# A gated MLP times a mixture of experts: operand rows kept tile by tile, expert loads moved forward, the threshold rounds reordered

## Chip, cores and metric

One NeuronCore of one Trainium2 chip runs the whole program. The metric is device time in microseconds, the median of several executions.

## The reference, cut to what matters

```python
xn = layernorm(x)                                   # 4*256 = 1024 rows of 512
s = silu(xn @ w_gate.T)                             # 1376 columns
s[the 688 smallest |s| of each row] = 0
s = (s * (xn @ w_up.T)) @ w_down.T                  # back to 512
scores = softmax(xn @ router_w + router_b) + router_bias        # 16 experts in 4 groups
gate = the 2 best experts out of the 2 best groups of each row
y = sum over experts: gate * ((silu(xn@w1+b1) * (xn@w2+b2)) @ w3 + b3)
z = (silu(xn@sw1+sb1) * (xn@sw2+sb2)) @ sw3 + sb3   # the shared expert, 256 wide
out = x + s * silu(y + z)
```

All is float32. In the gate, up, down and shared products each operand is split in a high and a low part, and a product is three matmuls (`product3`). The expert products are plain float32 matmuls.

## The kernel before, in words

The 1024 rows are 8 tiles of 128. TensorE (PE) goes through six stages in a fixed order. Each engine has its own instruction queue, written out by hand, and the queues are tied by semaphores; an instruction that waits holds back everything behind it on its engine.

1. Rows are normalised and transposed to `xnT_high` and `xnT_low`, laid out as [chunk of 512, all 1024 rows].
2. Gate product. Meanwhile VectorE (DVE) does the routing: each row's two experts, sorted into 16 full tiles of 128 slots (`slot_token`), with the expert of each tile in `tile_expert`.
3. Shared expert, first two products (`shared_psum`): the moving operand is a run of 512 rows of `xnT_high` or `xnT_low`.
4. Up product: 8 tiles of three column pieces in banks 0 to 5, one half of these for even tiles and the other for odd ones. PE may write tile t only when DVE has multiplied tile t-2 into `s` (`multiply_up`, semaphore `su_ready`).
5. Expert stage: 16 slot tiles in 8 pairs. A pair is two transposes of gathered rows (T), then, for each of its two tiles, the last product of the tile two back (Y, `project_y`) and the first two products of its own (H, `project_h`). ScalarE (ACT) copies the transposed rows (`copy_xgT`), applies silu (`silu_h`) and evicts y (`copy_y`); DVE multiplies (`mul_h`); SyncE (SP) loads weights and stores y (`serve_pair`, reading the expert's number with `expert_of`); GpSimd (POOL) gathers rows (`gather_tokens`). The rows have four buffers, `w12` two, `w3` two.
6. Down product of the 8 tiles, with the last product of the shared expert behind each tile (`shared_third`). It needs the down weights split in high (ACT) and low (seven chunks by POOL, four by DVE) parts (`wd_high_ready`, `wd_split`).

The threshold of the masked |s| is found by five rounds of counting, for tiles 0 to 3 and then, once these are masked and their magnitudes' space is free, for tiles 4 to 7. In a round DVE counts some tiles (`count`, `BY_DVE`), ACT the others (`count_tiles`), and DVE works out the next threshold (`narrow`), which both wait for. Then the eight largest counted values of each row are taken (`largest_counted`), the cut follows (`exact_threshold`, `check_cut`), the rows without a sure cut are summed over partitions (`sum_bad`, by POOL) and the mask is applied (`apply_mask`). In the second half a `multiply_up` comes behind each `narrow`. `general_search`, a slow fallback, reads the sum and skips itself here.

Several buffers share memory: `xg_more` (the rows' buffers 2 and 3) lies on `xnT_high`, and the down weights lie on the up weights. So `gather_tokens(2)` waits for the whole up product, since every tile has columns in every part of `xnT_high`. In `serve_pair` the order for slot tile j is: wait for Y of j-2, load `w3` of j, wait for H of j, load `w12` of j+2 (or only raise the semaphore, where the expert is the same), wait for the eviction of j-2, store it.

## Time and profile before

| | us |
|---|---|
| median of 3 runs (lowest, highest) | 323.52 (322.22, 324.37) |
| the profiled execution | 321.59 |
| its span, first to last instruction | 319.8 |
| PE busy in the span | 294.0 |
| DVE, ACT, POOL busy | 209.4, 131.5, 81.4 |

The profiled execution is 1.79 us longer than its span, and 1.93 us under the median. Durations in the rows are of this one execution. Times are counted from the start of the span.

### The profile page before, as it was taken

What the parts mean: (1) busy time and instruction counts of PE and PEld (TensorE: products, weight loads), DVE (VectorE), ACT (ScalarE), POOL (GpSimd) and SP (SyncE); (2) the same over time, 40 slices, a digit from 0 to 9 for tenths busy, and PEclk for the clock granted to TensorE, in tenths of its full rate; (3) what the DMA queues carried; (4) which work ended last, traced back from release to release, by engine and by line L of the source; (5) the groups of instructions that cost most, each with busy time, mean ns of one, the idle gap of its engine ahead of it and who ended that gap; (6) DMA issues with size and microseconds to landing.
All of it is one profiled execution on the core that took longest, in us unless ns stands there. A gap on an engine that the chain in (4) does not pass through costs nothing.

```text
span 319.8 us, 4355 instructions
## 1 busy us (share of the span) xinstructions
PE 294.0 (92%) x1480; PEld 244.4 (76%) x1480; DVE 209.4 (65%) x446; ACT 131.5 (41%) x210; POOL 81.4 (25%) x82
## 2 busy tenths in 40 slices
PE   0799999999999999589998889899799999999995
PEld 0699888887888888478888677688588888887883
DVE  4964388999899979899998915412746435522531
ACT  2566553796692105544413419454352202220200
POOL 5529000278201100000006413227535222022000
PEclk9999999999999999969999979999989999999999
DMA  7929950000900620000003998964845543324200
GB/s 235 373 82 321 398 203 2 1 1 3 335 20 0 181 88 1 0 2 0 0 2 90 313 321 259 360 231 161 243 157 160 167 131 92 107 67 129 68 33 33
DMA packets 22055, 42.95 MB, mean 134 GB/s; under 512 B 3185, under 2 KB 5281, under 8 KB 22034
## 3 DMA queue, kind: packets, MB, share of 16 engines
q1 hardware_dynamic: 18898, 34.25, 31.1%
q0 software_dynamic: 3136, 8.43, 8.9%
q8 instruction: 11, 0.18, 0.2%
q14 instruction: 10, 0.08, 0.1%
HBM read 30.07 MB, written 12.61 MB: 133 GB/s over the span
## 4 chain that ended last, share of the span: by engine, by line
PE 68%; DVE 15%; DMA 8%; issue 3%; SPq 2%; ACT 2%; POOL 1%; DVEq 0%; ACTq 0%
PE bank L1135 18%; PE bank L1137 18%; PE bank L1136 18%; PE bank L1235 5%; DMA w<-expert_w 5%; PE bank L1244 3%; PE bank L1279 3%; DVE top L914 2%; DVE work L913 2%; DVE w_low L1002 2%; DVE work L874 2%; DVE s L977 2%; PE bank L1145 1%; DMA s<-x 1%; DMA xg_more<-xn_rows,slot_token 1%
## 5 line engine op out<-in xcount | busy, mean ns | idle before, releaser
L1135 PE MATMUL bank<-w_high,xnT_high 128*128 128x512 f32 (+2 forms) x192 | 73.1, 381 | 4.7 <-DVE s L996 4.6
L1136 PE MATMUL bank<-w_low,xnT_high 128*128 128x512 f32 (+2 forms) x192 | 72.8, 379 | 0.0
L1137 PE MATMUL bank<-w_high,xnT_low 128*128 128x512 f32 (+2 forms) x192 | 72.6, 378 | 0.0
L1135 PEld LDWEIGHTS bank<-w_high,xnT_high 128*128 128x128 f32 x192 | 37.0, 193 | 11.2 <-DVE s L996 4.9
L1136 PEld LDWEIGHTS bank<-w_low,xnT_high 128*128 128x128 f32 x192 | 37.0, 193 | 5.8
L1137 PEld LDWEIGHTS bank<-w_high,xnT_low 128*128 128x128 f32 x192 | 36.9, 192 | 5.7
L1235 PEld LDWEIGHTS bank<-xgT,w 128*128 128x128 f32 x256 | 32.1, 199 | 8.5 <-issue 7.0
L542 ACT ACTIVATE act_junk<-mag_rows,cur 128x1376 bf16<-128x1376 f32 x20 | 28.8, 1442 | 19.2 <-DVE cur L907 14.1
L1135 PE MATMUL bank<-w_high,sdT_high 128*128 128x512 f32 (+1 forms) x88 | 35.2, 400 | 0.0
L1137 PE MATMUL bank<-w_high,sdT_low 128*128 128x512 f32 (+1 forms) x88 | 34.8, 396 | 0.0
L1136 PE MATMUL bank<-w_low,sdT_high 128*128 128x512 f32 (+1 forms) x88 | 34.6, 393 | 0.0
L1235 PE MATMUL bank<-xgT,w 128*128 128x128 f32 x256 | 32.8, 284 | 0.8 <-DMA w<-expert_w 0.4
L874 DVE TENSOR_SCALAR_CACHE_REDUCE work<-mag_rows,cur 128x1376 bf16<-128x1376 f32 x20 | 32.9, 1644 | 0.5
L1113 DVE TENSOR_TENSOR y_sb<-mix_g,bank 128x512 f32<-128x512 f32 x8 | 5.5, 688 | 40.7 <-PE bank L1137 40.0
L459 POOL DMA_INDIRECT xg_more<-xn_rows,slot_token x8 | 9.5, 1193 | 66.0 <-PE bank L1137 50.9
L444 POOL DMA_INDIRECT slot_token_dram<-token_no,list_at x16 | 17.0, 1063 | 33.5 <-issue 33.5
L1051 DVE SCALAR_TENSOR_TENSOR hT<-bank,tile_b,sil 128x128 f32<-128x128 f32 x16 | 5.6, 350 | 28.4 <-ACT sil L644 27.6
L1244 PE MATMUL bank<-w,hT 128*128 128x512 f32 x32 | 17.5, 629 | 6.0 <-DMA w<-expert_w 6.0
L687 ACT ACTIVATE sdT_high<-bank 128x512 fp32r<-128x512 f32 (+1 forms) x24 | 11.7, 561 | 26.0 <-PE bank L1279 26.0
L1136 PEld LDWEIGHTS bank<-w_low,sdT_high 128*128 128x128 f32 (+1 forms) x88 | 16.7, 190 | 4.0
L1137 PEld LDWEIGHTS bank<-w_high,sdT_low 128*128 128x128 f32 (+1 forms) x88 | 16.5, 188 | 4.1
L1135 PEld LDWEIGHTS bank<-w_high,sdT_high 128*128 128x128 f32 (+1 forms) x88 | 16.7, 190 | 3.8
(204 smaller groups left out, 472.9 us busy)
## 6 DMA issues: line engine op xcount, KB each, us to landing
slot_y<-y_sb SPq DMA_DIRECT2D x1, 4096.0 KB, 17.9
w<-expert_w SPq DMA_DIRECT2D x16, 256.0 KB, 3.8
slot_y<-y_sb SPq DMA_DIRECT2D x16, 256.0 KB, 3.2
w<-expert_w SPq DMA_DIRECT2D x6, 512.0 KB, 5.0
s<-w_gate_t SPq DMA_DIRECT2D x2, 1024.0 KB, 10.8
xn_rows<-mag_rows SPq DMA_DIRECT2D x1, 2048.0 KB, 8.6
w_raw<-w_up_t SPq DMA_DIRECT2D x2, 1024.0 KB, 7.1
w_raw<-w_down_t SPq DMA_DIRECT2D x2, 1024.0 KB, 7.6
```

The source lines that it names most:

```text
L444: pool.indirect_dma_start(out=slot_token_dram, out_offset=bass.IndirectOffsetOnAxis(ap=list_at[k][:, t:t + 1], axis=0), in_=token_no[:, t: ...
L459: pool.indirect_dma_start(out=xg_slots[j % 4], out_offset=None, in_=xn_rows, in_offset=bass.IndirectOffsetOnAxis(ap=slot_token[:, j:j + 1] ...
L542: nc.scalar.activation(act_junk[:], mag[:, i, :], ACT.Sign, bias=cur[h][:, 0, i:i + 1], scale=-1.0, accum_out=signs[h][:, i:i + 1]).then_i ...
L687: nc.scalar.activation(sdT_high[:, t % 2, 4 * q * P:(4 * q + n) * P], bank[q][:, 0:n * P], ACT.Copy).then_inc(S["sdT_high_ready"], 1)
L874: step(V.tensor_scalar(junk, mag[:, i, :], cur[h][:, 0, i:i + 1], None, ALU.is_le, ALU.add, accum_out=counted[h][:, i:i + 1]))
L913: step(V.scalar_tensor_tensor(work[:], mag[:, i, :], low[h][:, 0, i:i + 1], mag[:, i, :], ALU.is_le, ALU.mult))
L1135: TE.matmul(dst, stat_high, mov_high, start=first, stop=False)
L1136: TE.matmul(dst, stat_high, mov_low, start=False, stop=False)
L1137: return TE.matmul(dst, stat_low, mov_high, start=False, stop=last)
L1235: ins = TE.matmul(bank[2 + b][:, m * P:(m + 1) * P], w12[:, b, (m * HC + k) * M:(m * HC + k + 1) * M], xgT[:, b, k * P:(k + 1) * P], start ...
L1244: TE.matmul(bank[4 + b][:], hT[:, b, :], w3[:, b, 0:H], start=True, stop=True).then_inc(S["y_psum"], 1)
L1279: ins = TE.transpose(bank[q][0:b - a, (k % 4) * P:(k % 4 + 1) * P], s[:, t, a:b], ident[:])
```

## The change

- `xnT_high` and `xnT_low` become [tile, chunk, 128], so each tile is one run of memory. `xg_more` now covers tiles 0 and 1 of `xnT_high`: `gather_tokens(2)` waits for two up tiles in place of eight. A further pair of `w12` buffers (`w12_more`) covers tiles 0 to 3 of `xnT_low` and is loaded behind the fourth up tile. The shared products read 512 rows as four runs of 128.
- `w12` has four buffers, loaded four tiles ahead. `w3` is loaded only where the expert differs from the one two tiles back. Loads past the last slot tile are left out. For this, `serve_pair` is unrolled and reads one expert number more for each tile.
- All four down loads are issued at the end of the up product (the first two) and behind the second H (the others); their high parts are made by ACT chunk by chunk in pairs 3 to 7 (the eleventh behind the first `product_high`), their low parts by DVE from slot tile 9 on; POOL makes none. The first down tile waits chunk by chunk.
- The second half's rounds: DVE counts one tile, ACT three. `multiply_up(1)` moves behind the first `check_cut`, `multiply_up(2)` ahead of `search_start(1)`, and the others stand between `count` and `narrow`. All four `largest_counted` of the second half come in the expert stage.
- `sum_bad` becomes a matmul with a matrix of ones on PE, behind the first piece of up tile 2 and behind expert pair 2.

```diff
-    BY_DVE = (2, 2)
+    BY_DVE = (2, 1)
...
             [("xg_more", [P, 2, H], F32)], [("sdT_high", [P, 2, IC * P], F32R), ("mix_g", [P, 2, H], F32)],
-            [("xnT_high", [P, HC, T], F32R)])
-        sdT_low, x_end, xnT_low = overlay([("sdT_low", [P, 2, IC * P], F32R), ("x_end", [P, 2, H], F32)],
-                                          [("xnT_low", [P, HC, T], F32R)])
+            [("xnT_high", [P, NT, HC, P], F32R)])
+        w12_more, sdT_low, x_end, xnT_low = overlay([("w12_more", [P, 2, W12], F32)],
+                                          [("sdT_low", [P, 2, IC * P], F32R), ("x_end", [P, 2, H], F32)],
+                                          [("xnT_low", [P, NT, HC, P], F32R)])
         mix, g = mix_g[:, 0, :], mix_g[:, 1, :]
...
+            def load_w3(j, b, there=None):
+                e = expert_of(j)
+                def load():
+                    sp.dma_start(w3[:, b, :], expert_w3[bass.ds(e * P, P), :]).then_inc(w3_loaded[b], 16)
+                if there is None:
+                    load()
+                else:
+                    with sp.If(e == there):
+                        sp.sem_inc(w3_loaded[b], 16)
                     with sp.If(e != there):
...
                 sp.dma_start(slot_y[bass.ds(j * P, P), :], y_sb[:, b, :]).then_inc(y_stored[b], 16)
-            def serve_pair(p):
+            def serve_pair(p, odd, coming=None):
                 for b in range(2):
                     j = p * 2 + b
+                    before_it = expert_of(j - 2)
                     sp.wait_ge(S["y_psum"], j - 1)
-                    there = load_w3(j, b)
-                    sp.wait_ge(S["h_psum"], j + 1)
-                    load_w12(j + 2, b, there)
+                    there = load_w3(j, b, before_it)
+                    if coming is None:
+                        sp.wait_ge(S["h_psum"], j + 1)
+                        load_w12(j + 4, odd * 2 + b, there)
+                    else:
+                        with sp.If(coming):
+                            sp.wait_ge(S["h_psum"], j + 1)
+                            load_w12(j + 4, odd * 2 + b, there)
                     sp.wait_ge(S["y_ready"], j - 1)
...
             sp.dma_start(b3_all[E:E + 1, :], shared_b3).then_inc(S["b3_loaded"], 16)
-            there = [load_w12(b, b) for b in range(2)]
+            for b in range(2):
+                load_w12(b, b)
             for b in range(2):
                 load_w3(b, b)
+            sp.wait_ge(S["up_psum"], 4 * NP_)
+            for b in range(2):
+                load_w12(2 + b, 2 + b)
             def load_down_part(n):
...
                              ).then_inc(down_w_loaded[n], 16)
+            sp.wait_ge(S["up_psum"], NT * NP_)
+            load_down_part(0)
+            load_down_part(1)
             for b in range(2):
                 sp.wait_ge(S["h_psum"], b + 1)
-                load_w12(b + 2, b, there[b])
-            load_down_part(0)
-            serve_pair(1)
-            load_down_part(1)
-            serve_pair(2)
+                load_w12(b + 4, b, expert_of(b))
             load_down_part(2)
             load_down_part(3)
-            with sp.Fori(3, FULL_PAIRS) as p:
-                serve_pair(p)
+            for p in range(1, FULL_PAIRS):
+                serve_pair(p, p % 2, None if p + 2 < FULL_PAIRS else n_extra > p + 2 - FULL_PAIRS)
             with sp.If(n_extra > 0):
...
                 elif j == 2:
-                    pool.wait_ge(S["up_psum"], NT * NP_)
+                    pool.wait_ge(S["up_psum"], 2 * NP_)
...
                 nc.scalar.activation(y_sb[:, b, :], bank[4 + b][:], ACT.Copy).then_inc(S["y_ready"], 1)
-            def pair(p, parts=()):
+            def high_down(k):
+                act.wait_ge(down_w_loaded[k // 4 if k < IC - 1 else 3], 16)
+                rows = slice(0, P if k < IC - 1 else I_LAST)
+                nc.scalar.activation(down(w_high)[rows, k, :], down(w_raw)[rows, k, :], ACT.Copy
+                                     ).then_inc(S["wd_high_ready"], 1)
+            def pair(p, down_rows=()):
                 first, second = (isinstance(p, int) and p == n for n in range(2))
...
                         copy_y(p * 2 - 2 + b, b, None if second else p * 16 - 16)
-                    if parts:
-                        rows, chunks = DOWN_PARTS[parts[b]]
-                        act.wait_ge(down_w_loaded[parts[b]], 16)
-                        nc.scalar.activation(down(w_high)[rows, chunks, :], down(w_raw)[rows, chunks, :], ACT.Copy
-                                             ).then_inc(S["wd_high_ready"], 1)
                     silu_h(p * 2 + b, b)
+                    if down_rows:
+                        high_down(down_rows[b])
             n_extra = extra(act)
             act.wait_ge(S["tile_b12_ready"], 1)
-            for p in range(3):
-                pair(p)
-            for n in range(2):
-                pair(3 + n, parts=(2 * n, 2 * n + 1))
-            with act.Fori(5, FULL_PAIRS) as p:
-                pair(p)
+            for p in range(FULL_PAIRS):
+                pair(p, (p * 2 - 6, p * 2 - 5) if p >= 3 else ())
             with act.If(n_extra > 0):
...
             check_cut(0)
+            multiply_up(1)
             general_search(0)
-            dve.wait_ge(S["su_ready"], NP_)
+            dve.wait_ge(S["su_ready"], 2 * NP_)
             for i in range(HALF):
                 apply_mask(0, i)
-                if i == 1:
-                    dve.wait_ge(S["s_masked"], 2)
-                    multiply_up(1)
             b3_low()
             dve.wait_ge(S["s_masked"], HALF)
+            multiply_up(2)
             search_start(1)
...
                     count(1, i)
+                multiply_up(3 + n)
                 narrow(1, n)
-                multiply_up(2 + n)
-            largest_counted(1, 0)
-            multiply_up(NT - 1)
-            largest_counted(1, 1)
             def mul_h(j, b):
...
             dve.wait_ge(S["tile_b12_ready"], 1)
-            mul_h(0, 0)
-            for i in range(2, HALF):
+            for i in range(HALF):
                 largest_counted(1, i)
-                mul_h(i - 1, (i - 1) % 2)
+                mul_h(i, i % 2)
             exact_threshold(1)
-            mul_h(3, 1)
+            mul_h(4, 0)
             check_cut(1)
-            mul_h(4, 0)
+            mul_h(5, 1)
             general_search(1)
             for i in range(HALF):
-                mul_h(5 + i, (5 + i) % 2)
                 apply_mask(1, i)
-            for j in range(5 + HALF, FULL - 2):
-                mul_h(j, j % 2)
-            for i in range(HALF):
-                if i in (1, 3):
-                    mul_h(FULL - 2 + i // 2, i // 2)
-                k = BY_POOL + i
+                if i < HALF - 1:
+                    mul_h(6 + i, i % 2)
+            def low_down(k):
                 rows = slice(0, P if k < IC - 1 else I_LAST)
-                dve.wait_ge(S["wd_high_ready"], len(DOWN_PARTS))
+                dve.wait_ge(S["wd_high_ready"], k + 1)
                 V.tensor_tensor(down(w_low)[rows, k, :], down(w_raw)[rows, k, :], down(w_high)[rows, k, :].bitcast(F32),
                                 ALU.subtract).then_inc(S["wd_split"], 1)
+            LOW_AFTER = {9: (0, 1), 10: (2, 3), 11: (4,), 12: (5,), 13: (6,), 14: (7,), 15: (8,)}
+            for j in range(5 + HALF, FULL):
+                mul_h(j, j % 2)
+                for k in LOW_AFTER[j]:
+                    low_down(k)
             with dve.If(n_extra > 0):
...
             product_low(0)
+            low_down(IC - 2)
+            low_down(IC - 1)
             dve.wait_ge(S["z_high_ready"], 1)
...
                     for k in range(HC):
-                        rows, cols = slice(c * P, (c + 1) * P), slice(half * BANK, (half + 1) * BANK)
-                        ins = product3(dst[:], sw12_high[:, m * HC + k, rows], sw12_low[:, m * HC + k, rows],
-                                       xnT_high[:, k, cols], xnT_low[:, k, cols], k == 0, k == HC - 1)
+                        rows, tiles = slice(c * P, (c + 1) * P), slice(half * HALF, (half + 1) * HALF)
+                        ins = product3(dst[:].rearrange("p (t m) -> p t m", t=HALF), sw12_high[:, m * HC + k, rows], sw12_low[:, m * HC + k, rows],
+                                       xnT_high[:, tiles, k, :], xnT_low[:, tiles, k, :], k == 0, k == HC - 1)
                     ins.then_inc(S["shared_psum"], 1)
+            def sum_bad(h):
+                pe.wait_ge(bad_ready[h], 1)
+                TE.matmul(bank[BAD_BANK][:, 0:1], ones[:], bad[:], start=True, stop=True).then_inc(bad_summed[h], 1)
             for t in range(NT):
...
                     project(t, c, bank[3 * (t % 2) + c]).then_inc(S["up_psum"], 1)
+                    if t == 2 and c == 0:
+                        sum_bad(0)
             def transpose_xg(b, slot, loaded):
...
                         pe.wait_ge(S["su_ready"], NT * NP_)
-                    project_h(p * 2 + b, b, p * 16 + 16)
+                    project_h(p * 2 + b, b, odd * 2 + b, round4 * 16 + 16)
             n_extra = extra(pe)
...
             pair(1, 0, 1)
-            with pe.Fori(1, FULL_PAIRS // 2) as r:
+            pair(2, 1, 0)
+            sum_bad(1)
+            pair(3, 1, 1)
+            with pe.Fori(2, FULL_PAIRS // 2) as r:
                 for odd in range(2):
...
                     shared_third(t)
-                if t == 0:
-                    pe.wait_ge(S["wd_split"], IC)
-                elif t >= 2:
+                if t >= 2:
                     pe.wait_ge(S["o_ready"], t - 1)
...
                         pe.wait_ge(S["sdT_split"], 3 * t + k // 4 + 1)
+                    if t == 0:
+                        pe.wait_ge(S["wd_split"], k + 1)
                     cols = slice(k * P, (k + 1) * P)
```

## Rows read from the trace of the kernel before

**Rows 1.** Stages: us, PE, PEld, DVE, ACT, POOL busy, PE clock, DMA share, GB/s.

```profile
79.50:102.10 22.60, 22.60 (x98) 18.22 (x98) 20.67 (x41) 14.99 (x18) 3.29 (x4) 1.00 0.37 126
...
132.30:136.90 4.60, 0.02 (x1) 0.02 (x1) 4.19 (x16) 2.29 (x3) 0.00 (x0) 0.79 0.00 0
...
136.90:142.00 5.10, 5.10 (x12) 4.01 (x13) 4.89 (x11) 2.31 (x4) 0.00 (x0) 0.52 0.02 3
...
225.90:233.50 7.60, 5.73 (x28) 4.04 (x27) 4.28 (x6) 2.41 (x5) 2.08 (x2) 0.81 0.85 266
...
233.50:315.90 82.40, 82.34 (x388) 67.21 (x386) 36.27 (x53) 18.45 (x32) 16.82 (x16) 1.00 0.33 103
```

**Rows 2.** Timeline of PE, up stage: start, us, what, idle before and its releaser.

```profile
136.88 0.80 PE L1135 MATMUL bank<-w_high,xnT_high 128*128 128x512 f32 x1 [4.62 <-DVE s L996]
```

**Rows 3.** Timeline of PE, expert stage and the first down matmul.

```profile
169.24 1.03 PE L1227 MATMUL bank<-ident,xg 128*128 128x128 f32 x8
...
192.02 1.04 PE L1227 MATMUL bank<-ident,xg_more 128*128 128x128 f32 x8
...
225.87 1.36 PE L1279 MATMUL bank<-ident,s 128*128 128x128 f32 x11
...
229.97 1.54 PE L1244 MATMUL bank<-w,hT 128*128 128x512 f32 x2 [1.87 <-DMA w<-expert_w]
...
233.51 0.68 PE L1135 MATMUL bank<-w_high,sdT_high 128*128 128x512 f32 x1
```

**Rows 4.** Chain of waits, one expert pair and the last weight load: start, us, what.

```profile
213.71 0.87 PE bank L1227 x8
...
214.58 0.86 PE bank L1244 x2
...
215.44 1.78 PE bank L1235 x16
...
219.87 0.87 PE bank L1227 x8
...
226.23 3.51 DMA w<-expert_w
```

**Rows 5.** Timeline of DVE: check of the cut, narrowing, up multiplication, largest values.

```profile
118.14 0.16 DVE L936 TENSOR_REDUCE bad<-above 128x1 f32<-128x4 f32 x1
...
141.14 0.17 DVE L881 TENSOR_SCALAR cur<-signs 128x2 f32<-128x2 f32 x1
...
143.57 1.72 DVE L996 TENSOR_TENSOR s<-s,bank 128x512 f32<-128x512 f32 x3
...
170.62 1.64 DVE L913 SCALAR_TENSOR_TENSOR work<-mag_rows,low 128x1376 f32<-128x1376 f32 x1
...
184.88 0.16 DVE L936 TENSOR_REDUCE bad<-above 128x1 f32<-128x4 f32 x1
```

**Rows 6.** Timeline of ACT, two counts of one round.

```profile
130.76 1.44 ACT L542 ACTIVATE act_junk<-mag_rows,cur 128x1376 bf16<-128x1376 f32 x1 [0.98 <-DVE cur L869]
...
132.39 1.44 ACT L542 ACTIVATE act_junk<-mag_rows,cur 128x1376 bf16<-128x1376 f32 x1
```

**Rows 7.** Groups by line: count, busy us, mean ns, idle before.

```profile
L1181 PE MATMUL bank<-hits,ones 128*128 128x128 f32 x2 | 0.4, 276 | 0.0
...
L1078 DVE TENSOR_TENSOR w_low<-w_raw,w_high 128x512 fp32r<-128x512 f32 x3 | 4.3, 1443 | 0.0
```

**Rows 8.** DMA issues of the page: count, KB each, median us to landing.

```profile
w<-expert_w SPq DMA_DIRECT2D x16, 256.0 KB, 3.8
...
w<-expert_w SPq DMA_DIRECT2D x6, 512.0 KB, 5.0
```

**Rows 9.** Chain of waits, SP's queue at slot tile 8.

```profile
195.90 0.05 SPq L343
...
196.65 0.04 SPq L323
...
197.05 0.34 SPq L318
```

More of the change, by code:

```diff
@@ L49, in gated_block_kernel @@
     SLOTS = SLOT_TILES * P
-    LISTED = SLOT_TILES + 2
+    LISTED = SLOT_TILES + 4
     TABLES = 4 * NT * E
@@ L227, in gated_block_kernel @@
         xg_slots = [xg[:, 0, :], xg[:, 1, :], xg_more[:, 0, :], xg_more[:, 1, :]]
+        w12_slots = [w12[:, 0, :], w12[:, 1, :], w12_more[:, 0, :], w12_more[:, 1, :]]
         yk = [xg, xgT]
@@ L247, in gated_block_kernel @@
         out_stored, yk_loaded = pair_of("out_stored"), pair_of("yk_loaded")
-        w12_loaded, w3_loaded = pair_of("w12_loaded"), pair_of("w3_loaded")
+        w12_loaded, w3_loaded = [S[f"w12_loaded{n}"] for n in range(4)], pair_of("w3_loaded")
         xg_loaded = [S[f"xg_loaded{n}"] for n in range(4)]
@@ L311, in expert_of, with load_w12 @@
                 return sp.value_load(tile_expert[0:1, bass.ds(j, 1)], min_val=0, max_val=E - 1)
-            def load_w12(j, b, there=None):
+            def load_w12(j, slot, there=None):
                 e = expert_of(j)
                 def load():
-                    sp.dma_start(w12[:, b, :], expert_w12[bass.ds(e * P, P), :]).then_inc(w12_loaded[b], 16)
+                    sp.dma_start(w12_slots[slot], expert_w12[bass.ds(e * P, P), :]).then_inc(w12_loaded[slot], 16)
                 if there is None:
@@ L323, in load_w12 @@
                     with sp.If(e == there):
-                        sp.sem_inc(w12_loaded[b], 16)
+                        sp.sem_inc(w12_loaded[slot], 16)
+                    with sp.If(e != there):
+                        load()
[4 more added lines that the diff above has]
+                if there is None:
+                    load()
+                else:
+                    with sp.If(e == there):
+                        sp.sem_inc(w3_loaded[b], 16)
                     with sp.If(e != there):
@@ L462, in gather_tokens @@
                 ).then_inc(xg_loaded[j % 4], 16)
-            def sum_bad(h):
-                pool.wait_ge(bad_ready[h], 1)
-                pool.partition_all_reduce(bad_all[:], bad[:], P, bass.bass_isa.ReduceOp.add).then_inc(bad_summed[h], 1)
-            def low_down(k):
-                pool.wait_ge(S["wd_high_ready"], k // 4 + 1)
-                rows = slice(0, P if k < IC - 1 else I_LAST)
-                pool.tensor_tensor(down(w_low)[rows, k, :], down(w_raw)[rows, k, :], down(w_high)[rows, k, :].bitcast(F32),
-                                   ALU.subtract).then_inc(S["wd_split"], 1)
             for j in range(FULL):
                 gather_tokens(j)
-                if j == 1:
-                    sum_bad(0)
-                if j == 9:
-                    sum_bad(1)
-            for k in range(BY_POOL):
-                low_down(k)
             for q in range(PAIRS - FULL_PAIRS):
@@ L690, in _ @@
             product_high(0)
+            high_down(IC - 1)
             for b in range(2):
@@ L1228, in transpose_xg, with project_h @@
                 ins.then_inc(S["xgT_psum"], 1)
-            def project_h(j, b, loaded):
+            def project_h(j, b, slot, loaded):
                 pe.wait_ge(S["xgT_ready"], j + 1)
-                pe.wait_ge(w12_loaded[b], loaded)
+                pe.wait_ge(w12_loaded[slot], loaded)
                 for m in range(2):
                     for k in range(HC):
-                        ins = TE.matmul(bank[2 + b][:, m * P:(m + 1) * P], w12[:, b, (m * HC + k) * M:(m * HC + k + 1) * M],
+                        ins = TE.matmul(bank[2 + b][:, m * P:(m + 1) * P], w12_slots[slot][:, (m * HC + k) * M:(m * HC + k + 1) * M],
                                         xgT[:, b, k * P:(k + 1) * P], start=(k == 0), stop=(k == HC - 1))
```

28 lines of the change are left out of this document (11 added, 17 removed).

## The prediction

> **What bounds the kernel now.** I read the stages first, then PE's own timeline for its gaps, then the chain of waits for what ends each gap. PE works almost without pause in the shared stage and in the down stage [rows 1], so time can only come from what lies between: the up stage and the expert stage. Three places stand out. In the up stage PE waits 4.62 us for DVE's `multiply_up(2)` [rows 2], and in the 5.1 us behind this the granted clock is 0.52, that is nearly all at 1.2 GHz where the stages around it run at 2.4 [rows 1]. The expert stage takes from 169.24 to 225.87 [rows 3], 56.6 us, where eight pairs at the undisturbed pace would take 8 x 6.16 = 49.3: in the chain one pair begins at 213.71 and the next at 219.87 [rows 4]. And the change over to the down product takes 7.6 us [rows 3], because the last `w3` load is issued only at 226.23 and takes 3.51 [rows 4], so that PE waits 1.87 [rows 3] and then again runs partly at half clock (0.81 over this stretch [rows 1]).
>
> **The up stage.** PE's four tiles from 136.88 [rows 2] to 169.24 [rows 3] take 32.4 us; 5.1 x 0.48 = 2.4 of these are the half clock [rows 1], so a tile is 7.5 us at full clock. Tile 4 could begin at 136.88 - 4.62 = 132.3. In the new order DVE has to reach `multiply_up(2)` before that. It ends `check_cut` at 118.3 [rows 5]. `multiply_up(1)` follows at once (tile 1 is ready at 102.1 + 2 x 7.5 = 117.1) and takes 1.7 [rows 5], until 120.0. Meanwhile PE ends the first piece of tile 2 at 117.1 + 7.5 x 512/1376 = 119.9 and only then sums the uncertain rows; the nearest row, a matmul with the same ones, is 0.28 [rows 7], so I take 0.3 of PE, between 0 and 0.6. The sum is there at 120.3, which the moved multiplication hides; with that cover gone DVE would stand idle for 2 us. Before, the first count began at 130.76 [rows 6], with one multiplication of 1.7 inside the masking. Now that one is in the gap and `multiply_up(2)` is behind the masking, partly beside ACT's last magnitude: I take the first count 0.4 later, at 131.2 (from no later to 1.7 later), and `multiply_up(2)` done 0.9 ahead of it, at 130.3. That is 2 us ahead of PE's need, so the 4.62 and the 2.4 go and 0.3 comes: T of pair 0 begins at 169.24 - 6.7 = 162.5.
>
> **The rounds.** Three counts by ACT take 3 x 1.63 = 4.9 (132.39 - 130.76 for one [rows 6]). DVE's own count and `multiply_up`, about 1.7 each [rows 5, 6], fit beside them. Narrowing takes 143.57 - 141.14 = 2.43 [rows 5]. A round is 7.35, no longer than PE's tile, and each multiplication is due only a tile later, so PE shouldn't wait. The first narrowing has two steps fewer and the last only three, where 2.43 is twelve (estimates: 0.4 less, and 0.6 in all): the five rounds end at 131.2 + 4 x 7.35 - 0.4 + 4.9 + 0.6 = 165.7, ACT's part at 165.1.
>
> **The new wait.** PE has transposed the first rows at 162.5 + 0.9 = 163.4, but `copy_xgT(0)` is queued on ACT behind the fifth round's counts. With the copy (0.6, an estimate from 1.44 for 1376 columns [rows 6]) and up to 0.7 for ACT's reading of the list length, H of tile 0 begins between 165.7 and 166.4; I take 166.2. PE is idle for 2.8 us. After idle times of 1.87 and of 4.62 the clock fell to its lower level [rows 1 to 3], so I expect that here too; the two prices in the rows are 7.6 x 0.19 = 1.4 and 2.4, and I take 1.7.
>
> **The first three pairs** have two paths. PE: three pairs without the first T (0.87) and without two Y (0.86 each [rows 4]) are 18.5 - 2.6 = 15.9, so 166.2 + 15.9 + 1.7 = 183.8. DVE: before, the stretch from its second `largest_counted` (170.62) to the end of `check_cut(1)` (185.04) took 14.4 with three of these [rows 5]; a fourth adds two passes of 1.64 and one more `mul_h` 0.3, so 165.7 + 18.0 = 183.7. They meet, so the half clock is mostly hidden behind DVE. Then `sum_bad(1)` stands on PE between pairs 2 and 3, and all of pair 3 is queued behind it and so behind DVE's check: 0.3 and a little for the semaphores. Pair 3 begins at 184.4, where it began at 192.02 [rows 3]: 7.6 gained.
>
> **Pairs 3 to 7** keep the pace of 6.16 if loads don't hold them. Of 18 `w12` loads that the old order called for, only six were made [rows 8], since neighbours have the same expert: two at the start and at most four elsewhere. So most `w3` loads now become a raised semaphore. At the change of expert `w12` comes two pairs ahead; `w3` is issued behind Y two tiles back, has some 5.3 us from there, and takes 3.8 [rows 8] behind SP's own 1.5 to 2.5 (below): 0 to 1.4 lost, I take 0.3. The gathers come two pairs earlier than needed. The stage ends at 184.4 + 30.8 + 0.3 = 215.5.
>
> **The change over.** With no last `w3` load and no POOL chunk ahead of it, PE does the transposes (1.36), two Y (1.72) and the transposes again [rows 3 and 4], some 4.2 us: the first down matmul at 219.7 instead of 233.51 [rows 3]. DVE's eleven low parts are costed at nothing: at 1.44 each [rows 7], taken beside POOL's own, they are 16 us in the 25 us of pairs 4 to 7, where DVE otherwise makes a `mul_h` of 0.3 a tile; the last two come behind `product_low(0)`, by about 223, and are due at 219.7 + 9 x 0.7 = 226. If ACT's high parts were late, each chunk would cost PE what it lacks. The down stage (82.4 [rows 1]) has PE as its bound and doesn't change, nor do the 3.9 us from 315.9 to the span's end.
>
> **Sum.** 233.5 - 219.7 = 13.8 us. Against the profiled execution's own 321.59 that is 307.8; the median of the runs shown is 1.93 higher, so the prediction is 309.7.
>
> **Rivals.** (1) The wait that takes the place of the old one is deeper: rounds of 7.6 instead of 7.35 and a half clock not covered by DVE, 1.2 + 1.7 = 2.9, so 312.6. For it: ACT has no slack at all in a round, and both paths of the first pairs end together. Against it: DVE's path is measured almost whole. (2) SP becomes the bound. Between 195.90 and 197.05 it reads one expert's number (0.75, with the loop's register work) and takes two branches (0.40) [rows 9]. Per tile it now has three reads, two such pairs of branches and a store's issue (as 0.34): up to 3.4 us against PE's 3.08. With 14 tiles that is 4.5 us, so 314.2. Against it: unrolled, the reads lose the register work, and 2.6 is as likely as 3.4. The Trainium skill ("Runtime: NRT & Kernel Launch", section "Instruction fetch mechanics") says that fetching runs ahead in sequence and that a taken branch out of the fetched window stalls the engine until its target is fetched; by it the unrolled branches would add to the 3.4, and no run here shows such a stall. (3) The skipping doesn't do what it says, because the expert changes more often than the loads suggest, or the semaphores come as late as the loads did: the 1.87 and 1.4 of the end return, 313.0. (4) Slower than before: the shared stage's moving operand is now four runs of 128 with a jump between. No row shows PE reading such runs. The stage is 22.6 us of nothing but these matmuls [rows 1]; if runs cost it a second pass, it is 22.6 longer, less the 13.8: 332.3. It decides from 61% more per matmul. I see no reason for a gain, and the lower end is no cost; the rows of PE hold only unbroken runs, and I take that end because the matmul still streams 512 columns. The Trainium skill ("SBUF — State Buffer", section "Door 1: The DMA port swizzle (why `[64,N]` ≈ `[32,N]`)") says that reads lose speed where consecutive ones leave a 16-byte line; with 128 floats in a run that is an argument against this rival, which no run here shows.
>
> **How the numbers follow.** Forecast 0.70, rivals (1) 0.14, (2) 0.08, (3) 0.04, (4) 0.04. The range goes down to 306.5, for a profile that is typical of the new median and no loss at the change of expert, and up to 315, which takes in rivals (1) to (3). Within 1% (what a measurement of this kernel can tell from no change) or slower by more than that needs rival (4) or several together: faster 0.93, same 0.03, slower 0.04.
>
> **What would show it.** Right: no idle PE between up tiles; an idle of 2 to 3 us before H of tile 0 with ACT's fifth count as its releaser; pair 3 near 184.4; no `w3` wait before the last Y; the first down matmul near 220 and a down stage of 82.4. Wrong: the matmuls of the shared stage further apart than before, SP's reads ending what Y or H waits for, or `sum_bad(1)` holding PE for a microsecond or more.

## The result, and the profile after

The changed kernel takes 312.26 us (median of 4 runs, 311.55 to 313.07) where the kernel before takes 322.95 (4 runs, 322.22 to 324.37): ratio 0.9665, 95% interval 0.9619 to 0.971. It is faster by 10.7 us, not by the 13.8 forecast; the time lies inside the range. The profiled execution took 311.9, its span is 310.2. Some executions of a kernel are slower as a whole; the medians here are of all executions, the ratios of the others alone.

Five stretches of PE's timeline, by the same instructions in both kernels ([rows 2, 3] for before), show where the gain came from and where part of it went back:

| stretch of the span (us) | before | forecast | after |
|---|---|---|---|
| until T of pair 0 | 169.24 | 162.5 | 162.48 |
| T of pair 0 to T of pair 3 | 22.78 | 21.9 | 21.02 |
| pairs 3 to 7, until the products are transposed | 33.85 | 31.1 | 36.49 |
| change over, until the first down matmul | 7.64 | 4.2 | 4.04 |
| from there to the end | 86.29 | 86.3 | 86.17 |

The up stage, the first pairs and the change over gave 6.8, 1.8 and 3.6 us. Pairs 3 to 7 took 2.6 **more** than before, and 5.4 more than forecast.

The stages of the changed kernel (stretch, its us, then busy time of PE, PEld, DVE, ACT and POOL, granted clock, DMA share, GB/s) answer to [rows 1]:

```profile
79.60:102.20 22.60, 22.60 (x98) 18.20 (x98) 20.79 (x41) 15.04 (x18) 3.50 (x4) 1.00 0.36 126
...
183.50:220.00 36.50, 33.39 (x223) 27.33 (x223) 14.69 (x23) 18.32 (x39) 7.71 (x6) 0.95 0.55 184
220.00:224.00 4.00, 4.00 (x27) 2.99 (x26) 3.35 (x7) 3.81 (x9) 0.00 (x0) 1.00 0.18 68
224.00:306.30 82.30, 82.14 (x389) 67.00 (x387) 36.86 (x55) 17.76 (x31) 16.26 (x16) 1.00 0.34 106
```

The shared stage takes the 22.60 that it took before. In pairs 3 to 7 PE is idle for 36.50 - 33.39 = 3.1 us, and its clock is 0.95; in the change over PE has no idle time left, and behind it 0.16 us. PE's own timeline (start, us, instruction, idle time before it and what ended that) answers to [rows 2, 3]:

```profile
120.03 0.28 PE L1213 MATMUL bank<-bad,ones 128*128 128x1 f32 x2
...
162.48 1.03 PE L1233 MATMUL bank<-ident,xg 128*128 128x128 f32 x8
165.17 3.84 PE L1241 MATMUL bank<-xgT,w 128*128 128x128 f32 x32 [1.66 <-ACT xgT L638]
...
183.25 0.38 PE L1213 MATMUL bank<-bad,ones 128*128 128x1 f32 x2
...
192.16 2.05 PE L1241 MATMUL bank<-xgT,w 128*128 128x128 f32 x16 [0.57 <-ACT xgT L638]
...
199.82 1.12 PE L1250 MATMUL bank<-w,hT 128*128 128x512 f32 x2 [2.08 <-ACT y_sb L651]
201.11 3.53 PE L1241 MATMUL bank<-xgT,w_more 128*128 128x128 f32 x16 [0.17 <-ACT xgT L638]
204.92 1.12 PE L1250 MATMUL bank<-w,hT 128*128 128x512 f32 x2 [0.28 <-DMA w<-expert_w]
...
219.99 1.36 PE L1288 MATMUL bank<-ident,s 128*128 128x128 f32 x11
...
224.03 0.48 PE L1136 MATMUL bank<-w_high,sdT_high 128*128 128x512 f32 x1
```

No up tile waits any more: the 4.62 of [rows 2] is gone. Of the four releasers from 192.16 on, three are given as ACT. One of these is misleading: by the kernel, Y of slot tile 8 (199.82) asks only for the evictions up to Y of tile 6, which ended at 195.26. What it still lacked was its `w3`, issued at 196.62 and 3.1 us on the way. Without that wait the H behind it would still have stood until 201.11 for `copy_xgT`, so ACT's lateness holds PE either way. ACT itself was waiting. Its evictions of Y in this stretch:

```profile
187.18 0.60 ACT L651 ACTIVATE y_sb<-bank 128x512 f32<-128x512 f32 x1 [1.92 <-DMA slot_y<-y_sb]
190.25 0.60 ACT L651 ACTIVATE y_sb<-bank 128x512 f32<-128x512 f32 x1 [1.70 <-DMA slot_y<-y_sb]
194.66 0.60 ACT L651 ACTIVATE y_sb<-bank 128x512 f32<-128x512 f32 x1 [2.06 <-DMA slot_y<-y_sb]
199.20 0.60 ACT L651 ACTIVATE y_sb<-bank 128x512 f32<-128x512 f32 x1 [3.16 <-DMA slot_y<-y_sb]
```

Each waits until the store of Y two tiles back has left its buffer, and the next tile's `copy_xgT` is queued behind it. Why the stores are late stands in SP's timeline:

```profile
180.76 0.36 SPq L318 DMA_DIRECT2D w<-expert_w  x1
181.17 0.60 SPq L344 DMA_DIRECT2D slot_y<-y_sb  x1
185.00 0.36 SPq L318 DMA_DIRECT2D w<-expert_w  x1
185.40 0.43 SPq L344 DMA_DIRECT2D slot_y<-y_sb  x1
```

and in the chain of waits (start, us, what):

```profile
182.37 0.99 SPq L311
...
185.40 4.76 DMA slot_y<-y_sb
...
195.09 0.81 SPq L311
...
200.17 4.52 DMA w<-expert_w
```

In a turn with a load `serve_pair` waits for H of its tile, issues the 512 KB load, and only then stores the Y of two tiles back. The store of 185.40 is issued right behind a load and needs 4.76 us to land. With four buffers the change of expert needs four of these loads, issued between 180.76 and 193.52, where before it needed two, at 197.05 [rows 9] and 200.40; each keeps a store back.

SP is also late by its own instructions. Between 180.76 and 200.17 it waited only once, for 0.4 us, and never for H. A turn with a load took 4.1 to 4.4 us (180.76, 185.00, 189.10, 193.52), where PE needs 3.08 for a tile. A turn has three reads of an expert's number (L311), and behind each of the four loads one of them took 0.93 to 1.01 us; the median of all 48 is 0.27. So two things make a store late here, its place in the order and the length of SP's turn. The experiments separate them.

### The profile page after: what moved, and what is told of

Same layout as the page of the kernel before. It is cut to its first block, busy times and chain, and to the rows that moved or that the text cites. A ratio compares the mean times of both kernels' runs of the same rounds, so it can differ in the third digit from the quotient of the medians.

```text
span 310.2 us, 4313 instructions
## 1 busy us (share of the span) xinstructions
PE 289.3 (93%) x1484; PEld 240.5 (78%) x1484; DVE 202.8 (65%) x443; ACT 138.6 (45%) x227; POOL 72.1 (23%) x73
## 4 chain that ended last, share of the span: by engine, by line
PE 72%; DVE 9%; ACT 8%; DMA 4%; SPq 3%; issue 2%; DVEq 0%; ACTq 0%
PE bank L1136 19%; PE bank L1138 19%; PE bank L1137 19%; ACT act_junk L542 7%; PE bank L1241 5%; PE bank L1288 3%; PE bank L1250 3%; SPq L311 2%; DVE s L978 2%; DMA slot_y<-y_sb 2%; DMA s<-x 2%; DMA w<-expert_w 1%; PE bank L1146 1%; DVE work L914 1%; DVE top L915 1%
## 5 line engine op out<-in xcount | busy, mean ns | idle before, releaser
L1136 PE MATMUL bank<-w_high,xnT_high 128*128 128x512 f32 (+2 forms) x192 | 71.8, 374 | 0.7 <-issue 0.6
L1137 PE MATMUL bank<-w_low,xnT_high 128*128 128x512 f32 (+2 forms) x192 | 71.5, 372 | 0.0
L1138 PE MATMUL bank<-w_high,xnT_low 128*128 128x512 f32 (+2 forms) x192 | 71.5, 372 | 0.0
L542 ACT ACTIVATE act_junk<-mag_rows,cur 128x1376 bf16<-128x1376 f32 x25 | 36.1, 1442 | 14.9 <-DVE cur L908 8.8
L477 POOL DMA_INDIRECT xg<-xn_rows,slot_token x8 | 10.4, 1303 | 66.6 <-PE bank L1233 50.1
L875 DVE TENSOR_SCALAR_CACHE_REDUCE work<-mag_rows,cur 128x1376 bf16<-128x1376 f32 x15 | 24.7, 1646 | 0.5
L495 POOL DMA_INDIRECT xg<-slot_y,slot_of x8 | 8.1, 1016 | 64.4 <-DVE mix_g L1102 35.5
L1241 PEld LDWEIGHTS bank<-xgT,w_more 128*128 128x128 f32 x128 | 16.9, 208 | 4.4 <-issue 2.4
L1241 PEld LDWEIGHTS bank<-xgT,w 128*128 128x128 f32 x128 | 15.1, 192 | 5.8 <-ACT xgT L638 4.1
L703 ACT ACTIVATE mix_g<-mix_g 128x512 f32<-128x512 f32 x8 | 5.1, 632 | 32.6 <-DVE mix_g L1102 32.6
```

Source lines behind the costliest of these rows:

```text
L477: pool.indirect_dma_start(out=xg_slots[j % 4], out_offset=None, in_=xn_rows, in_offset=bass.IndirectOffsetOnAxis(ap=slot_token[:, j:j + 1] ...
L495: pool.indirect_dma_start(out=yk[k][:, t % 2, :], out_offset=None, in_=slot_y, in_offset=bass.IndirectOffsetOnAxis(ap=slot_of[k][:, t:t + ...
L542: nc.scalar.activation(act_junk[:], mag[:, i, :], ACT.Sign, bias=cur[h][:, 0, i:i + 1], scale=-1.0, accum_out=signs[h][:, i:i + 1]).then_i ...
L875: step(V.tensor_scalar(junk, mag[:, i, :], cur[h][:, 0, i:i + 1], None, ALU.is_le, ALU.add, accum_out=counted[h][:, i:i + 1]))
L1136: TE.matmul(dst, stat_high, mov_high, start=first, stop=False)
L1137: TE.matmul(dst, stat_high, mov_low, start=False, stop=False)
```

## Experiments

Two theories were set against each other from the start: the **order** in `serve_pair` (the store behind H's wait and behind the load), or one of the two resources that the four loads and the new branches use up, DMA or SP. Later runs take the change apart. The table sums up PE's timeline of each kernel; all are timed against the kernel before, whose median was 322 to 324 in each comparison.

| kernel | pairs 3 to 7 | change over | median us | ratio to before, 95% |
|---|---|---|---|---|
| before | 33.85 | 7.64 | 322.95 | |
| after | 36.49 | 4.04 | 312.26 | 0.9665 (0.9619 to 0.971) |
| e1_store_first | 33.04 | 4.04 | 308.35 | 0.9559 (0.9467 to 0.9651) |
| e2_no_reload | 32.60 | 4.04 | 307.02 | 0.9514 (0.943 to 0.9599) |
| e3_one_read | 35.61 | 4.04 | 311.35 | 0.9632 (0.9521 to 0.9743) |
| e4_order_only | 38.05 | 6.17 | 315.66 | 0.9741 (0.9601 to 0.9882) |
| e5_w3_always | 37.07 | 5.39 | 312.12 | 0.9674 (0.9615 to 0.9732) |
| e6_old_rounds | 36.83 | 4.04 | 318.36 | 0.9893 (0.983 to 0.9955) |
| e7_store_first_one_read | 31.41 | 4.04 | 306.55 | 0.9504 (0.9455 to 0.9553) |
| e8_last_loads | 36.87 | 6.50 | 316.56 | 0.9837 (0.9737 to 0.9937) |
| e9_two_buffers | 35.14 | 4.04 | 311.63 | 0.9699 (0.96 to 0.9798) |
| e10_two_buffers_best | 31.84 | 4.04 | 306.78 | 0.9542 (0.946 to 0.9624) |

**e1_store_first.** In `serve_pair` the store moves ahead of the wait for H and the load:

```diff
                     there = load_w3(j, b, before_it)
+                    sp.wait_ge(S["y_ready"], j - 1)
+                    store_y(j - 2, b)
                     if coming is None:
...
-                    sp.wait_ge(S["y_ready"], j - 1)
-                    store_y(j - 2, b)
```

> The changed kernel with one move: in each tile's turn SP stores the evicted y before it waits for H and loads the next w12, not after. Theory (stores stand too long in SP's queue, behind the H wait, the reads and a 512 KB load; copy_y waits for them, the copy of the next rows is queued behind copy_y on ACT, and PE waits for that, 2.08 us at the worst, with the clock falling after it): the waits of copy_y before slot tile 9 shrink from 1.7 to 3.2 us to under 1, PE's pairs 3 to 7 go from 36.5 us to about 32, 308 in all (ratio to the kernel before 0.953 instead of 0.9665). Rival A (the stores land late because four 512 KB loads share the DMA engines with them, whatever the order): they still land in about 5 us, at most 1 us gained, 311 to 312. Rival B (SP is the bound by its own instructions, some 3.4 us a tile): the same instructions in another order, 312.

The same bytes move, and pairs 3 to 7 take 33.04 instead of 36.49. One wait of ACT for a store is left; what remains on PE is the late second weights (`w3`). Timelines of ACT and PE:

```profile
195.53 0.60 ACT L651 ACTIVATE y_sb<-bank 128x512 f32<-128x512 f32 x1 [0.82 <-DMA slot_y<-y_sb]
...
198.60 1.12 PE L1250 MATMUL bank<-w,hT 128*128 128x512 f32 x2 [1.30 <-DMA w<-expert_w]
...
201.87 1.12 PE L1250 MATMUL bank<-w,hT 128*128 128x512 f32 x2 [0.36 <-DMA w<-expert_w]
```

The order is the cause of most of the loss: all loads and all of SP's instructions are still there. What it changes is above all when a store goes out. Three of the four stores that stood behind a load now leave 0.4 to 0.6 us after their eviction, the fourth 2.0, where it was 1.7 to 3.3. On the way they gain less: 3.5, 5.3, 4.1 and 4.4 us instead of 5.9, 4.8, 5.1 and 5.2. So the loads under way still slow a store that goes out ahead of the next one: without them (e2) three of the four take 2.5 to 3.7.

**e2_no_reload.** At the change of expert `w12` is not loaded: the branch raises the semaphore in place of the load, so the tiles of the second expert are computed with the first one's `w12`.

```diff
...
                     with sp.If(e != there):
-                        load()
+                        sp.sem_inc(w12_loaded[slot], 16)
```

> The changed kernel without the four w12 loads at the change of expert: the branch that loaded only raises the semaphore, so tiles 8 to 15 use the first expert's first two weights (their loads are left out). SP's instructions stay the same but for the DMA issue. Theory: the stores are issued as late as before but no longer behind a load, land in about 3.3 us instead of 5, and the waits of copy_y shrink to at most 1 us: 308 to 309. Rival A (shared DMA engines): 308 as well. Rival B (SP bound by its instructions): 312, the stores issued every 4 us as now.

With SP's reads, branches and order unchanged and only the four loads gone, pairs 3 to 7 take 32.60. The same four stores land after 5.6, 2.6, 2.5 and 3.7 us, and in these turns SP stands idle again, for 0.3 to 1.0 us at a time. SP's instructions without the loads therefore don't bound the stage. Whether a load hurts by its place ahead of the store or by its traffic this run can't tell, since both theories expected the same here; e1 does. The two waits for `w3` that PE has left, 0.96 and 0.27, are like those of e1_store_first.

**e3_one_read.** Each tile's expert is read once and kept in a register; the order stays.

```diff
...
-                    before_it = expert_of(j - 2)
+                    before_it = known[j - 2] if isinstance(j, int) else expert_of(j - 2)
...
```

> The changed kernel with each expert's number read once and kept in a register: one read per tile on SP instead of three, the loads and their order unchanged. Theory: a store is issued 1 to 1.5 us earlier but still behind the loads, so about half of the loss returns: 309.5 to 310.5. Rival A (shared DMA engines): 312, the landing times are the same. Rival B (SP bound by its instructions): the whole loss returns, 308.

311.35 lies between the theory and rival A. Pairs 3 to 7 come to 35.61, 0.9 less than after, and ACT still waits 2.97 for a store. SP is no longer short of time: in three of the four turns with a load it stands idle for about 1.5 us, waiting for H. The stores behind the loads still take 5.0 to 6.4 us. Fewer instructions help SP little while the stores stand behind H's wait and the loads. Timelines of ACT and of PE, which shows the same pattern as after, a long wait and then matmuls at the lower clock:

```profile
199.54 0.60 ACT L655 ACTIVATE y_sb<-bank 128x512 f32<-128x512 f32 x1 [2.97 <-DMA slot_y<-y_sb]
...
201.07 1.58 PE L1254 MATMUL bank<-w,hT 128*128 128x512 f32 x2 [2.47 <-DMA w<-expert_w]
202.44 3.18 PE L1245 MATMUL bank<-xgT,w_more 128*128 128x128 f32 x16
```

**e4_order_only.** The kernel before with the new order of DVE and ACT alone (one count by DVE and three by ACT, `multiply_up(1)` ahead of the masking, `multiply_up(2)` behind it, the others one round earlier, all `largest_counted` of the second half in the expert stage).

```diff
...
+            multiply_up(1)
-            dve.wait_ge(S["su_ready"], NP_)
+            dve.wait_ge(S["su_ready"], 2 * NP_)
-                if i == 1:
-                    dve.wait_ge(S["s_masked"], 2)
-                    multiply_up(1)
+            multiply_up(2)
...
-                multiply_up(2 + n)
+                multiply_up(3 + n)
...
```

> The kernel before with only the reordering on DVE and ACT: one count by DVE and three by ACT in the second half's rounds, the up multiplications moved, all four largest_counted in the expert stage; layout, loads, down weights and the sum by POOL as before. If the up stage's gain is this reordering alone, the 4.62 us wait and the half clock behind it (together 7) go, PE ends the up product near 162.2, and the old waits of the expert stage stay: 316 to 318. If the new layout is needed for it, the rows' gather behind the whole up product and the later DVE path take most of it back: 320 to 323.

315.66 is a little under the 316 to 318 expected. T of pair 0 is at 161.88, so the whole gain of the up stage comes from this reorder. In the expert stage the earlier start is partly taken back: pair 3 begins 9.0 us earlier than before, but the `w12` loads of the second expert are issued only 4.9 earlier (192.15 and 195.48), and pairs 3 to 7 need 38.05. PE's timeline has waits for three kinds of loads, a `w3` of the first expert, `w12` at the change of expert, and the last `w3`:

```profile
186.51 1.22 PE L1239 MATMUL bank<-w,hT 128*128 128x512 f32 x2 [2.41 <-DMA w<-expert_w]
...
200.77 2.02 PE L1230 MATMUL bank<-xgT,w 128*128 128x128 f32 x16 [1.77 <-DMA w<-expert_w]
...
225.21 1.12 PE L1239 MATMUL bank<-w,hT 128*128 128x512 f32 x2 [1.86 <-DMA w<-expert_w]
```

**e5_w3_always.** The changed kernel, with every `w3` loaded instead of skipped.

```diff
...
-                if there is None:
-                    load()
-                else:
-                    with sp.If(e == there):
-                        sp.sem_inc(w3_loaded[b], 16)
-                    with sp.If(e != there):
-                        load()
+                load()
...
```

> The changed kernel with w3 loaded for every tile, as before the change, and all else as changed. If the skipped loads are what freed the change over to the down product (1.87 us of waiting and 1.4 of half clock before), that wait comes back, and with a 256 KB load ahead of every store the waits of copy_y grow: 315 to 317. If the change over was freed by the order of the loads alone, it stays near 312.

The first outcome missed and the second came: 312.12, the time of the changed kernel. In the medians the skipping of `w3`, to which the prediction put the change over, is worth nothing. The profiled execution, at 314.21 the slowest of the four, is less clear. Of its 5.39 for the change over, 1.19 is idle time for which the profile shows no releaser. The last `w3` load is issued at 220.01 and lands at 223.5, before its Y; without that idle time its Y would have waited for it by about 0.5, an estimate from these rows. That is little beside the 1.87 of [rows 3]. So something else had made this load late before; e8 asks what.

**e6_old_rounds.** The changed kernel with the old order of DVE and ACT, that is e4's edit the other way round.

```diff
...
-            multiply_up(1)
-            dve.wait_ge(S["su_ready"], 2 * NP_)
+            dve.wait_ge(S["su_ready"], NP_)
+                if i == 1:
+                    dve.wait_ge(S["s_masked"], 2)
+                    multiply_up(1)
-            multiply_up(2)
...
-                multiply_up(3 + n)
+                multiply_up(2 + n)
...
```

> The changed kernel with DVE and ACT in the second half's rounds and in the first expert pairs ordered as before: two counts each, the up multiplications behind the narrowing, two of the largest_counted ahead of the expert stage; layout, loads, down weights and the sum on PE as changed. The 4.62 us wait and the half clock behind it return on PE. If all 7 us return at the end: 319. If the first pairs then run at PE's pace, since DVE has half of their extra work behind it and ACT copies the first rows at once, 3 to 4 return: 315 to 316.

318.36, near the 319 of a full return: the wait of the up stage is back, and T of pair 0 stands at 169.29.

```profile
137.62 0.71 PE L1140 MATMUL bank<-w_high,xnT_high 128*128 128x512 f32 x1 [4.89 <-DVE s L997]
...
169.29 1.03 PE L1237 MATMUL bank<-ident,xg 128*128 128x128 f32 x8
```

From there to T of pair 3 it takes 19.23, 1.8 less than after. Pairs 3 to 7 take 36.83, starting 5 us later than after: the late stores come with the order on SP, whatever the start.

**e7_store_first_one_read.** e1 and e3 together, with the read of the next `w12`'s expert ahead of the waits.

```diff
...
+                    if coming is None:
+                        known[j + 4] = expert_of(j + 4)
+                    sp.wait_ge(S["y_ready"], j - 1)
+                    store_y(j - 2, b)
...
-                    sp.wait_ge(S["y_ready"], j - 1)
-                    store_y(j - 2, b)
```

> The changed kernel with both: SP stores y before it waits for H, each expert's number is read once, and the read stands ahead of the waits. Theory (stores behind loads, and SP's lag of 1.3 to 2.4 us a tile through reads that take up to 1 us while the DMA engines are busy, which in the store-first run makes Y of tile 8 wait 1.30 us for its w3): pairs 3 to 7 take 31 to 31.8 us instead of 36.5 (33.0 with the stores first alone), 306 to 307. Rival (the loads' own landing time, not SP, holds tile 8): 308, as with the stores first alone.

306.55, the best of this study, 5.7 below the changed kernel. Pairs 3 to 7 take 31.41, beside the 31.1 of the forecast; the only wait that PE has left there is

```profile
197.26 1.12 PE L1256 MATMUL bank<-w,hT 128*128 128x512 f32 x2 [0.30 <-DMA w<-expert_w]
```

and the clock is full. With the order mended, SP's reads are what is late next: saving them takes the 1.30 and 0.36 of e1 down to 0.30.

**e8_last_loads.** e5 with one thing of the old order put back: in the last pair SP loads the `w12` of the next two tiles, which nobody uses, each behind a wait for H.

```diff
...
-                    else:
+                    elif not isinstance(p, int) or p != FULL_PAIRS - 2:
+                        if isinstance(p, int):
+                            sp.wait_ge(S["h_psum"], j + 1)
+                            load_w12(j + 2, b, before_it)
                         with sp.If(coming):
```

> The kernel e5_w3_always (every w3 load made) with one thing of the old order put back: during the last pair SP again loads the first weights of the next two tiles, which nobody uses, each ahead of the store and so ahead of the w3 load of the tile behind it. Theory: the change over was long before because these two loads of 512 KB stood ahead of the last w3 load, not because that load was made; then the last w3 load is issued about 1 us later against PE's transposes of the products, PE waits for it by 1.5 to 2, and the time is 1.5 to 3.5 over the 312.1 of e5_w3_always: 313.5 to 315.5. Rival: the unrolled loop or the earlier stage made the room, and these loads cost nothing: 311.5 to 312.5, with no wait for w3 ahead of the last Y.

SP's timeline at the end of the stage:

```profile
217.78 0.34 SPq L332 DMA_DIRECT2D w<-expert_w  x1
219.86 0.34 SPq L318 DMA_DIRECT2D w<-expert_w  x1
220.42 0.35 SPq L338 DMA_DIRECT2D slot_y<-y_sb  x1
223.00 0.34 SPq L332 DMA_DIRECT2D w<-expert_w  x1
```

and PE's:

```profile
225.75 1.12 PE L1247 MATMUL bank<-w,hT 128*128 128x512 f32 x2 [2.21 <-DMA w<-expert_w]
```

The first unused load (219.86), with its wait for H, and the store stand ahead of the last `w3`, which goes out at 223.00 instead of 220.01, and the old wait is back ([rows 3] has 1.87). The median is 4.4 above e5, over the 1.5 to 3.5 expected. The profiled executions are only 1.5 apart (315.71 and 314.21), and 1.1 of that is in the change over (6.50 for 5.39); where the rest of the medians' difference lies isn't settled.

**e9_two_buffers** and **e10_two_buffers_best.** The changed kernel, and e7, with two `w12` buffers; the load comes one pair ahead instead of two.

```diff
...
-        w12_slots = [w12[:, 0, :], w12[:, 1, :], w12_more[:, 0, :], w12_more[:, 1, :]]
+        w12_slots = [w12[:, 0, :], w12[:, 1, :], w12[:, 0, :], w12[:, 1, :]]
...
-                        load_w12(j + 4, odd * 2 + b, there)
+                        load_w12(j + 2, (2 - odd * 2) + b, there)
...
```

> The changed kernel with two buffers for the first expert weights instead of four, so that a tile's weights are asked for one pair ahead (when H of the tile two back has ended) instead of two; the skipping and the order of DVE are those of the changed kernel. Theory: early weights are what the four buffers gave; without them PE waits for w12 at the first two tiles of the second expert, as in e4_order_only by 0.7 and 1.8, and in pairs 3 to 7 the other waits (for stores) shrink, since the four loads stand elsewhere: 312 to 315. Rival: four buffers gave nothing, or cost, since two pairs ahead the loads meet the stores: 309 to 312, with pairs 3 to 7 at 34 us or less where the changed kernel took 36.5.

> The best kernel so far (e7_store_first_one_read, 306.6) with two buffers for the first expert weights in place of four. In e9_two_buffers the weights' waits at the second expert (0.99 and 2.82) stood in for the stores' waits of the changed kernel, and the time stayed. Theory: with the stores out of the way the early weights are worth what those waits come to; issued one pair ahead and now behind the store too, they make PE wait some 4 us in all at the second expert: 309.5 to 311.5. Rival: four buffers give nothing in this order either, since the store that has gone ahead frees SP in time: 306 to 307.5.

311.63 and 306.78: no difference to four buffers in either order. In e9 the time is the rival's, but pairs 3 to 7 took 35.14, not the 34 or less that it asked for. The waits change their name: PE stands 0.99 and 2.82 for `w12` where after it stood for ACT and `w3`. In e10 the first load of the second expert is issued at 187.04 and PE waits for it by

```profile
191.53 2.02 PE L1244 MATMUL bank<-xgT,w 128*128 128x128 f32 x16 [0.56 <-DMA w<-expert_w]
```

and by nothing for the next. The theory expected about 4 us there and fell.

## Why the prediction was right, and where it was wrong

**The up stage** went as worked out: `check_cut` ends at 118.3, the sum of the uncertain rows costs PE 0.28, the first count is at 131.28 (131.2 forecast), T of pair 0 at 162.48 (162.5). e4 and e6 show by both edits that this is the reorder's doing; by e6 it is worth about 6 us of the 10.7. The gathers, the down weights and the sum on PE were not taken apart.

**The rounds and the new wait.** The rounds took 7.24 each from the second on, and 6.8 for the first, where 7.35 and 6.95 were forecast, and the reading of the list length fitted inside ACT's last count, with `copy_xgT` directly behind it. So PE was idle for 1.66 instead of 2.8 before H of tile 0, and the matmuls behind it ran at 2.4 GHz: the 1.7 us for the lower clock were not paid. H began at 165.17 instead of 166.2, and pair 3 at 183.50 instead of 184.4. This last is DVE's doing, one of the two paths that the prediction had meeting there: PE stood twice 0.67 for `mul_h`, and `check_cut(1)` ended at 183.20 (183.7 forecast), just ahead of `sum_bad(1)` at 183.25. Rival (1) fell with it.

**Pairs 3 to 7** is the step that failed: 0.3 over the pace of the pairs was forecast, and 5.7 came (36.49 for 30.8). "0 to 1.4 lost, I take 0.3" looked at PE's weight loads alone and at nothing that the moved loads push back. (Its own terms, 3.8 and 1.5 to 2.5 against 5.3, give 0 to 1.0.) 5.0 us are shown by one comparison: 36.50 us of after's stage hold 33.39 of busy PE, and 31.50 us of e7's hold 31.20, with the same 223 matmuls. So 2.8 is idle time and 2.2 longer matmuls, 1.8 of it by the granted clock of 0.95 over the stage. What was not costed is the store that stands in SP's queue behind H's wait and a 512 KB load; moving it ahead gave 3.45 of these pairs (e1). Rival (2), the time that SP's own instructions take, came half true: its "up to 3.4 us" a tile were 4.1 to 4.4 at the change of expert, and SP's reads stand in the chain that ends in a wait of Y (0.28 at 204.92), which the prediction named as a sign of being wrong. It isn't the first cause, since with one read per tile (e3) SP stood idle again and only 0.9 came back. With the stores ahead, though, saving the reads gave 1.6 more (e7 over e1).

That the stores would be late could have been read before: in the trace of the kernel before, ACT's evictions of Y at the change of expert already wait for stores:

```profile
202.59 0.60 ACT L651 ACTIVATE y_sb<-bank 128x512 f32<-128x512 f32 x1 [2.35 <-DMA slot_y<-y_sb]
206.12 0.60 ACT L651 ACTIVATE y_sb<-bank 128x512 f32<-128x512 f32 x1 [1.73 <-DMA slot_y<-y_sb]
```

**The change over** took 4.04 (4.2 forecast), but half of its reason was wrong. e5 shows that the skipped `w3` was hardly needed for it, and e8 that a load which the new code no longer makes in the last pair, with its wait for H, had held the last `w3` back. Before, it was issued at 224.48, a store at 225.02 and the last `w3` at 226.23 [rows 4]. The prediction counted only what was issued, not what stood in front.

**DVE's low parts** cost nothing, as said. They took less than half of the 1.44 of [rows 7]. POOL no longer works beside them; that this is the reason was not tried. The groups by line (count, busy us, mean ns):

```profile
L1071 DVE TENSOR_TENSOR w_low<-w_raw,w_high 128x512 fp32r<-128x512 f32 (+1 forms) x11 | 7.2, 681 | 0.0
```

**Rival (4)** fell: 22.60 us for the shared stage with runs of 128. **Rival (3)** took the skipping for the source of the change over's gain; e5 shows that skipping can be left out at no cost in the median.

**The total** is in part luck. The spans differ by 4.2 us (310.2 against 319.8 - 13.8 = 306.0), the medians only by 2.6: the prediction added 1.93 for the median over the profiled execution, and this time it was 0.36.

## What to carry to other kernels

Before a load is moved on a queue, list what stands behind it there and who waits for that: here the stores behind the loads cost 3.9 us (e1), and the earlier start of the loads gained nothing (e9, e10). Put the transfer that frees a buffer ahead of the wait and the load that serves a later tile; this one swap, with one read per tile, gave 5.7 us more, while two extra buffers gave nothing in either order. When a late load is found, ask what was issued ahead of it before skipping the load itself. And hold a releaser that the profile names against the count that the kernel waits for: the longest wait of pairs 3 to 7 was put down to the wrong engine.

## What the runs showed of the hardware

**A store lands late while large loads are under way.** The four stores right behind 512 KB loads took 4.8 to 5.9 us. Issued ahead of the loads (e1) they took 3.5 to 5.3, and with these loads left out (e2) 5.6, 2.6, 2.5 and 3.7. In the changed kernel each of the four landed 0.6 to 0.7 us behind the load ahead of it. The Trainium skill ("DMA: Bandwidth & Descriptors", section "Two DMAs through the same engine are not ordered") says that within one queue of one DMA engine descriptors start in order; these rows show landings and no starts, and the landings fit.

**One read can take four times another.** SP's read of an expert's number into a register (L311) takes 0.27 us at the median of 48, but 0.93 to 1.01 once in each of the four turns behind a 512 KB load. In e1, with the same loads, the longest took 0.74 between 180.5 and 198; what decides is not shown.

**The clock after a wait.** Behind 2.08 (after) and 2.47 (e3) of idle PE the matmuls ran at 1.2 GHz; behind 1.66 (after), 2.21 (e8) and 2.82 (e9) they ran at 2.4. The stages view shows it by the granted clock (the column behind POOL): in after over 202 to 204, 2 us behind the wait, in e9 for 8 us with the wait inside.

```profile
202.00:204.00 2.00, 2.00 (x11) 2.00 (x11) 0.00 (x0) 0.05 (x1) 0.00 (x0) 0.50 0.69 262
```

The same view of e9:

```profile
195.00:203.00 8.00, 5.18 (x39) 4.30 (x39) 3.43 (x5) 3.36 (x7) 1.80 (x2) 1.00 0.64 226
```

So the length of one wait alone didn't decide it, and a price for it in a forecast should be a chance, not a sum. What decides was not tried.
